# The fold of the queries, head by head in the two halves of the array

## The edit

Each head's fold becomes matmuls of its own: 64 rows (one head's) by 128 columns of weights, streaming that head's 64 queries, with the two heads in the upper and the lower 64 rows of the array and in two neighbouring PSUM banks. The zeros of the block diagonal are no longer streamed. The three products of the split stay, so a fold has 12 matmuls of 64 columns where it had 6 of 128. ScalarE and VectorE read the two banks with two instructions each (one for each `k`) where they had one. The eight folds before the loop go round two double banks where they went round five single ones.

```diff
-    M0 = m.ps("M0", [P, 512])
-    M1 = m.ps("M1", [P, 512])
-    M2 = m.ps("M2", [P, 512])
-    M3 = m.ps("M3", [P, 512])
+    M03 = m.ps("M03", [P, 2, 512])
+    M12 = m.ps("M12", [P, 2, 512])
+    M0, M1, M2 = M03[:, 0, :], M12[:, 0, :], M12[:, 1, :]
...
-    fold_banks = [M0, Ub, M1, M2, M3]
+    fold_banks = [M03, M12]
...
-        def fold(p, parity, bank=M0):
+        def fold(p, parity, bank=M03):
             for k in range(KD):
-                mm = mm3(pe, bank[:, k * P:(k + 1) * P], [w[:, p, k * P:(k + 1) * P] for w in wkT],
-                         [q[:, p, :] for q in BD[parity]])
+                for n, (w, q) in enumerate(((0, 0), (0, 1), (1, 0))):
+                    for e in range(2):
+                        h = slice(e * HD, (e + 1) * HD)
+                        mm = pe.matmul(bank[:, e, k * NQ:(k + 1) * NQ], wkT[w][h, p, k * P:(k + 1) * P], BD[parity][q][h, p, h],
+                                       start=n == 0, stop=n == 2)
             mm.then_inc(fold_ready, 1)
...
+    def heads(banks, k):
+        return banks[:, :, k * NQ:(k + 1) * NQ]
+
+    def by_head(folded, p, k):
+        return folded[:, k, p, :].rearrange("d (e q) -> d e q", e=2)
...
-        def fold_hi_(count, p, bank=M0):
+        def fold_hi_(count, p, bank=M03):
             act.wait_ge(fold_ready, count)
-            split_hi(act, qf[0][:, :, p, :], by_k(bank), SA / (SA * SW)).then_inc(fold_hi, 1)
+            for k in range(KD):
+                ins = split_hi(act, by_head(qf[0], p, k), heads(bank, k), SA / (SA * SW))
+            ins.then_inc(fold_hi, 1)
...
-        def fold_lo_(count, p, bank=M0):
+        def fold_lo_(count, p, bank=M03):
             dve.wait_ge(fold_hi, count)
-            split_lo(dve, qf[1][:, :, p, :], by_k(bank), qf[0][:, :, p, :], SA / (SA * SW)).then_inc(fold_lo, 1)
+            for k in range(KD):
+                ins = split_lo(dve, by_head(qf[1], p, k), heads(bank, k), by_head(qf[0], p, k), SA / (SA * SW))
+            ins.then_inc(fold_lo, 1)
```

## The computation

```python
def stream(W_k, W_v, ctx):
    kh = _heads(ctx @ W_k)
    vh = _heads(ctx @ W_v)
    a = softmax(einsum('bihd,bjhd->bhij', q, kh) * SCALE, axis=-1)
    return einsum('bhij,bjhd->bihd', a, vh)
out = out + stream(Wk_ap, Wv_ap, ctx_a) * (tanh(beta) + 1.0)
```

## The kernel as it stood

| What | Before |
|---|---|
| Median time | 1705.51 us |
| The profiled execution: its time, its span | 1705.01 us, 1703.3 us |
| TensorE matmuls: busy, count | 1583.2 us (93%), 13085 |
| VectorE busy | 1048.2 us (62%) |
| ScalarE busy | 823.9 us (48%) |
| GpSimd busy | 682.3 us (40%) |
| `q_fold_l` on VectorE in the loop's groups | 126 instructions, mean 425 ns |

### Its profile

The page is one execution under the profiler, slowest core; times in us unless marked ns, Lnnn a source line. Parts: engine busy times, 40 slices in busy tenths (PEclk is TensorE's granted clock), DMA queues, the critical chain, the costliest instruction groups (busy, mean ns, idle before and its releaser), DMA issues. The chain is left out here.

```text
span 1703.3 us, 32952 instructions
## 1 busy us (share of the span) xinstructions
PE 1583.2 (93%) x13085; PEld 1114.7 (65%) x13085; DVE 1048.2 (62%) x2378; ACT 823.9 (48%) x1378; POOL 682.3 (40%) x613
## 2 busy tenths in 40 slices
PE   6955999999999999999999999999999479799997
PEld 3623777777777777777777777777777355544543
DVE  5543566565666656566665666666565457746886
ACT  7532545555555555555554555555444413344332
POOL 3121445353454535444453545445354417100222
PEclk9976999999999999999999999999999789897999
DMA  6875778787878879789887888978876300201110
GB/s 184 221 277 131 147 156 166 153 186 137 171 157 150 169 158 184 140 161 165 152 162 158 179 143 158 171 146 181 143 143 114 90 13 2 76 1 35 40 38 25
DMA packets 569114, 229.22 MB, mean 135 GB/s; under 512 B 516307, under 2 KB 555423, under 8 KB 566913
## 3 DMA queue, kind: packets, MB, share of 16 engines
q1 hardware_dynamic: 568961, 227.12, 64.7%
HBM read 68.63 MB, written 32.58 MB: 59 GB/s over the span
## 5 line engine op out<-in xcount | busy, mean ns | idle before, releaser
L813 POOL TENSOR_TENSOR prob_l<-prob,prob_h 128x768 f16<-128x768 f32 (+1 forms) x256 | 409.0, 1618 | 644.4 <-ACT prob_h L1040 644.4
L52 PE MATMUL U_bank<-ctx_h,probT_h 128*128 128x256 f16 (+1 forms) x1536 | 419.0, 273 | 0.2 <-DMA probT_l<-prob_l 0.2
L54 PE MATMUL U_bank<-ctx_h,probT_l 128*128 128x256 f16 (+1 forms) x1536 | 418.5, 272 | 0.0
L53 PE MATMUL U_bank<-ctx_l,probT_h 128*128 128x256 f16 (+1 forms) x1536 | 418.4, 272 | 0.0
L1109 DVE TENSOR_REDUCE maxes<-S 128x1 f32<-128x512 f32 (+1 forms) x384 | 261.6, 681 | 207.4 <-PE S L54 206.9
L1032 ACT ACTIVATE prob<-S,negmax 128x1508 f32<-128x1508 f32 x128 | 193.9, 1515 | 309.8 <-DVE negmax L1114 309.8
L52 PE MATMUL S<-ctxT_h,q_fold_h 128*128 128x512 f16 (+2 forms) x1024 | 323.0, 325 | 14.1 <-DMA ctxT_l<-ctx_l 8.4
L53 PE MATMUL S<-ctxT_l,q_fold_h 128*128 128x512 f16 (+2 forms) x1024 | 332.3, 325 | 0.0
L54 PE MATMUL S<-ctxT_h,q_fold_l 128*128 128x512 f16 (+2 forms) x1024 | 313.4, 325 | 0.0
L1040 ACT ACTIVATE prob_h<-prob 128x768 f16<-128x768 f32 (+1 forms) x256 | 198.4, 829 | 0.3
L54 PEld LDWEIGHTS U_bank<-ctx_h,probT_l 128*128 128x128 f16 (+1 forms) x1536 | 150.1, 98 | 17.7
(11 more groups left out here) (357 smaller groups left out, 3085.8 us busy)
## 6 DMA issues: line engine op xcount, KB each, us to landing
ctx_nat<-in_ctx SPq DMA_DIRECT2D x16, 1408.0 KB
skew_score_scratch<-rel_ext SPq DMA_DIRECT2D x32, 280.0 KB, 3.6
expert_f<-in_w SPq DMA_DIRECT2D x24, 256.0 KB, 3.3
kt_scratch<-KT SPq DMA_DIRECT2D x4, 1488.0 KB, 12.9
KT_b<-kt_scratch SPq DMA_DIRECT2D x16, 372.0 KB, 3.3
v_scratch<-v_out SPq DMA_DIRECT2D x11, 512.0 KB, 5.0
V_b<-v_scratch SPq DMA_DIRECT2D x16, 308.0 KB
rel_q<-skew_score_scratch SPq DMA_DIRECT2D x64, 77.0 KB, 2.6
```

Source lines behind the costliest of these rows:

```text
L52: pe.matmul(out, lh, rh, start=first, stop=False)
L53: pe.matmul(out, lh, rl, start=False, stop=False)
L54: return pe.matmul(out, ll, rh, start=False, stop=last)
L813: pool.tensor_tensor(lo[:, c], prob[:, c], hi[:, c], ALU.subtract).then_inc(psplit_lo, 1)
```

## Forecast, written ahead of the run

TensorE, never resting in the cross-attention, was taken as the bound. Folds +7, reading +4 and start +2 us gave 1705.5 + 13, a little less if the halves partly overlap: 1716 us, range 1694 to 1734.

## On the chip

New time over old: 1.0027, so close to no change.

The kernel after takes 1710.40 us (median of 18 runs), the kernel before, in the same number of runs, 1705.64 us: a ratio of 1.0027, 95% interval 1.0017 to 1.0038. The change makes the kernel 0.27% slower, 4.8 us.

The account below looks back on a forecast made before the run.

Parts of the forecast that it names:

- +7 us for the folds: Cross-attention loop: a fold holds TensorE 0.45 us instead of 0.39, 120 x 0.06 = +7 us.
- +4 us for the reading of the folds: Smaller ScalarE and VectorE PSUM reads delay the low half TensorE awaits once per batch: 15 x 0.25 = +4 us.
- +2 us for the start: Before the loop: two double banks instead of five stall the first eight folds, partly behind loads: +2 us.
- little or no overlap: In each fold, the array halves' twelve short matmuls hardly run together, needing 0.3 to 0.35 us.
- a small cost of changing the array, 0.03 us: Around each fold: each change between whole and split array costs TensorE an estimated 0.03 us.
- the other way: Halves overlap, fold about 0.25 us, 120 x -0.14 = -17 us, kernel 1694 us; faster overall given 0.27.
- The rate of short matmuls: In the fold: 33-column matmuls follow at 0.03 us, so twelve of 64 columns need 0.3 to 0.35 us without overlap.

## Afterwards

### Why the prediction was right in direction and wrong in size

The forecast was 1716 us, 10.5 us slower; it came to 4.8 us slower, inside the range of 1694 to 1734, but less than half as much as forecast. Of its three terms, +7 us for the folds came out at +6.4, by two errors that cancelled; +4 us for the reading of the folds and +2 us for the start failed.

**The main cause.** Each change from the whole array to two halves and back holds TensorE up. The fold (the queries times the key weights, once a round) is such a visit to the split array. Its first matmul starts 0.205 us behind the last context matmul, not 0.109; behind the fold's last matmul it takes 0.123 us, against 0.029 with the same short matmuls on the whole array; the matmul after that is 0.010 us later. Together that is 0.096 + 0.094 + 0.010 = 0.20 us a visit, while TensorE waits for nothing that the profile shows. The fold itself became 0.147 us shorter (from its first start to the next matmul 0.335 us with six 128-column matmuls; 0.159 + 0.029 = 0.188 with six pairs). 0.20 - 0.147 = 0.053 us a fold, x 120 = 6.4 us, in a stage in which TensorE is busy 99.7% of the time. Made at half as many visits the same matmuls took 1705.3 us, at twice as many 1729.0 us, against 1710.4 us; with the same short matmuls over all 128 rows, and so with no change of the array, the gaps were gone and the kernel took 1708.1 us (not clear of either kernel; the gaps are read from its trace). The Trainium skill, "TensorEngine Tiling (Array Packing)", Key Properties, says that changing the tiling mode drains TensorE; these runs agree in so far as both changes leave a gap, at 0.20 us for a change and its return.

**The fold's term was right in sum by luck, wrong in both parts.** The prediction put +0.06 us on a fold, from "little or no overlap" of the two halves and a small cost of changing the array, 0.03 us, for which it had no row. It measured +0.052 us, from full overlap, which saved 0.147 us, and a change that costs 0.20 us. The overlap is real: the pairs start 3 ns apart, six pairs in 0.159 us, and when the six matmuls of one head came before those of the other in the program, a second row of starts set in behind the third matmul of the first, 12 starts in 0.231 us. The prediction also named the other way, that the halves overlap, a fold falls from 0.39 to about 0.25 us and the kernel ends at 1694 us. That was right on the overlap: on its ruler, from the fold's first weight load to that of the next work, the fold fell to 0.28 us. But the first gap lies ahead of that weight load, where this ruler doesn't reach: from the load before it to the fold's first load it is 0.308 us, where it was 0.109.

**The rate of short matmuls was right.** From 33-column matmuls 0.03 us apart the prediction took 0.3 to 0.35 us for twelve of 64 columns that don't overlap; on the whole array they took 0.349 us, 0.029 us each, no better than six of 128 columns (0.335 us). The Trainium skill, "TensorE: Matmul & The Clock Gate", section "Wait — 56ns, not 53.3ns?", gives N / 2.4 GHz and 2.5 ns; for 64 columns an estimate by it is 29 ns, and this agrees.

**The step that failed is the reading of the fold, +4 us.** ScalarE and VectorE now read each fold in two instructions, and the prediction added 0.25 us more wait in each of 15 batches, at the place where TensorE, by the row it read, waits for the low half of a fold before it turns U. The weight load's wait there went from 10.6 to 11.9 us over the loop, +1.3 us, and from matmul start to matmul start the step is 0.9 us longer, not 4.

Two things went otherwise. First, what ends last at this place is not the low half: in the sixth round of a batch VectorE ends the text's sums, then forms the low half, then `u_sb`, and the turn of U starts 0.15 us behind `u_sb` and 0.80 us behind the low half, before and after (medians of 15 batches). Each engine's reading got dearer by 0.06 us only (VectorE 0.43 to 0.49 us, ScalarE 0.37 to 0.43), and ScalarE's high half is there 0.7 us before VectorE comes to use it; of the reading in this round only VectorE's 0.06 us lies on the way to `u_sb`. Second, TensorE itself comes to this wait later, by the longer rounds, so that the two delays lie side by side and do not add. The profiled executions show it, over the loop and against the kernel after the change, in us from matmul start to matmul start:

| What differs from the kernel after | Context and fold matmuls | Last score matmul to the turn of U | The loop |
|---|---|---|---|
| Two folds a visit, half as many visits | -11.6 | +2.7 | -3.8 |
| The kernel before: six matmuls, read in one piece | -6.2 | -0.9 | -4.2 |
| The same short matmuls on the whole array | -4.4 | +1.6 | -3.4 |
| One head's six matmuls ahead of the other's | +8.6 | -1.9 | +6.2 |
| Two visits a fold | +26.3 | -5.8 | +20.0 |

In the kernels that read a fold in two instructions (all rows but the second, and the kernel after itself), the shorter the folds, the longer TensorE stands ahead of the turn of U: 22 to 36% of what the folds gain or lose comes back there. On the whole array, where the fold is nearly as short as before (0.458 us against 0.444), the step is 2.5 us longer than before; the longer folds after the change hide 1.6 of these 2.5 us. 15 x 0.06 us would be 0.9 us; which part of VectorE's earlier work makes the rest of the 2.5 was not traced.

**The start, +2 us, did not come either.** The prediction had the first eight folds stall on two double banks where five single ones were. TensorE does wait for the first folds' low halves, 6.5 us where it was 2.6 us; its wait for the transposed context fell at the same time from 4.2 to 1.7 us. From the first fold to the first `u_sb` it is 41.9 us against 42.8 before, and 42.8 to 43.5 us in the four other kernels with two double banks, so no cost of 2 us shows.

What is left open: the traces give 6.4 us for the folds, and 8 x 0.054 us a typical batch, where the runs give 4.8 us; the interval of 0.17 to 0.38%, 2.9 to 6.5 us, holds both. In the profiled pair the loop is 4.2 us longer: 6.2 us more for the context and fold matmuls and 0.9 us more ahead of the turn of U, less 2.9 us at other steps, 1.2 of them ahead of the turn of the text's probabilities. That last step alone took between 4.5 and 8.6 us in the six profiled executions, so these 2.9 us are not shown to come from the change. What holds TensorE within a gap, the emptying of the array or a weight load that is not taken ahead, no run here tells apart.

### What to carry to other kernels

Matmuls in two halves of the array's rows do run side by side, but a visit costs: here 0.20 us against 0.029 us saved for each pair of 64-column matmuls, so about seven pairs in a row only pay for the change (0.20 / 0.029). Against 128-column matmuls on a block diagonal, 0.056 us each, a pair saves 0.027 us, and it takes eight or more (0.20 / 0.027). Gather the split work into few long visits, or leave it on the whole array with the zeros. With twelve pairs a visit the kernel here took 1705.3 us, no clear gain over the kernel before (a ratio of 0.999, 0.9975 to 1.0004), so the count of pairs is an estimate from the starts and not a measured gain. And do not add up delays that end in the same wait: only the later one counts. Nor is the instruction that a wait's row names always the last: here `u_sb` ended 0.65 us after the one named.

### What was not expected

- The halves of the array each keep their own line: with one head's six matmuls ahead of the other's in the program, the second head's first started 0.076 us after the first head's first, ahead of three that precede it in the program (starts at 0.097, 0.126 and 0.155 us). Which row of starts is which head is inferred from their spacing, 0.029 to 0.038 us in each; that the order differs is plain from the fifth start, a high-high product, where the program's fifth matmul is a high-low one. The Trainium skill, "TensorE: Matmul & The Clock Gate", section "The mechanism", has matmuls start strictly in the program's order; between the two halves these starts differ, and the measurement decides.
- Streaming the zeros of a block diagonal costs nothing beside two matmuls of half the columns: 0.335 us for six of 128 columns, 0.349 us for twelve of 64.
- The cost of a visit does not depend on its length: 0.205 us ahead and 0.122 to 0.123 us behind it with three, six or twelve pairs.
